# Eight-core transformer layer: head projections one step ahead, SBUF mapped anew, residual loads on another queue

**Trace summary.** How to read it: one execution, slowest core, us unless ns; L and a number is a source line. 1 busy time by engine, 2 the same in 40 slices (tenths; PEclk the granted TensorE clock), 3 DMA queues, 4 the chain that set the end, 5 groups by cost and what they waited for, 6 DMA issues and landing times.

```text
span 2753.9 us, 33948 instructions; the slowest of 8 cores (2697.4 to 2753.9 us)
## 1 busy us (share of the span) xinstructions
PE 2166.9 (79%) x11172; PEld 1073.2 (39%) x11172; DVE 795.0 (29%) x1215; ACT 780.7 (28%) x855; POOL 418.3 (15%) x683
## 2 busy tenths in 40 slices
PE   6989979796534845666677999999999999999751
PEld 6745434342112322222233444444444554444320
DVE  4422122001422144555553030212124222310123
ACT  3225112120123433555543213131312441212010
POOL 2123000002323000000012011111011320000324
PEclk9999989998767976777799989999999999999986
DMA  9979967889986499622245928473426885667797
GB/s 230 174 200 234 186 206 151 258 216 263 329 237 154 79 114 118 114 57 57 47 69 83 177 58 136 109 129 95 86 100 222 241 270 189 229 233 285 243 343 238
DMA packets 158833, 479.12 MB, mean 174 GB/s; under 512 B 15408, under 2 KB 37696, under 8 KB 143824
## 3 DMA queue, kind: packets, MB, share of 16 engines
q0 software_dynamic: 48336, 249.90, 45.3%
q1 hardware_dynamic: 110336, 227.05, 24.8%
HBM read 481.30 MB, written 174.06 MB: 238 GB/s over the span
## 4 chain that ended last, share of the span: by engine, by line
PE 57%; DMA 15%; DVE 7%; issue 6%; SPq 6%; ACT 3%; POOL 3%; another core or an unknown queue 2%; DVEq 0%; POOLq 0%; ACTq 0%
PE PS L381 15%; PE PS L526 9%; PE PS L514 8%; PE PS L315 6%; PE PS L337 4%; DMA xps<-xq 4%; PE PS L413 4%; PE PK L261 3%; DMA xq<-x 3%; SPq L1307 2%; SPq L1343 2%; PE PS L402 2%; DMA st<-hss 2%; PE PS L450 2%
## 5 line engine op out<-in xcount | busy, mean ns | idle before, releaser
L381 PE MATMUL PS<-whole,st 128*128 x1872 | 450.5, 401 | 146.0 <-DMA st<-hss 88.8
L381 PEld LDWEIGHTS PS<-whole,st 128*128 128x128 bf16 x1872 | 189.6, 102 | 390.5 <-issue 207.9
L526 PE MATMUL PS<-mw,hM 128*128 128x512 bf16 x1024 | 241.2, 400 | 0.0
L514 PE MATMUL PS<-yT,mw 128*128 128x512 bf16 x1024 | 236.0, 395 | 6.0 <-DMA mw<-w 4.8
L315 PE MATMUL PS<-yT,ws 128*128 128x512 bf16 x1024 | 227.8, 384 | 3.0 <-DVE ct L642 3.0
L337 PE MATMUL PS<-ws,hT 128*128 128x512 bf16 x1024 | 225.1, 382 | 0.1
L957 ACT COPY ob<-PS 128x1024 f32<-128x1024 f32 x80 | 79.3, 991 | 454.7 <-PE PS L381 276.2
L526 PEld LDWEIGHTS PS<-mw,hM 128*128 128x128 bf16 x1024 | 105.1, 104 | 132.2 <-issue 24.3
L514 PEld LDWEIGHTS PS<-yT,mw 128*128 128x128 bf16 x1024 | 103.4, 102 | 136.1 <-issue 24.8
L557 DVE BATCH_NORM_STATS2 bst<-PS 128x6 f32<-128x512 f32 x64 | 41.4, 689 | 390.9 <-PE PS L481 390.9
L381 PE MATMUL PS<-whole,xp 128*128 x624 | 150.1, 384 | 4.7 <-issue 3.7
(11 more groups left out here) (157 smaller groups left out, 2397.2 us busy)
## 6 DMA issues: line engine op xcount, KB each, us to landing
st<-hss SPq DMA_DIRECT2D x76, 512.0 KB, 7.9
os<-ob SPq DMA_DIRECT2D x76, 512.0 KB, 6.6
whole<-wexp POOLq DMA_DIRECT2D x32, 1024.0 KB, 34.2
mw<-w POOLq DMA_DIRECT2D x32, 1024.0 KB, 13.8
wbs<-wexp POOLq DMA_DIRECT2D x32, 1024.0 KB, 15.2
whole<-wbs POOLq DMA_DIRECT2D x32, 1024.0 KB, 14.9
xss<-xp SPq DMA_DIRECT2D x38, 512.0 KB, 6.0
hss<-hq SPq DMA_DIRECT2D x76, 256.0 KB, 3.8
```

The costliest lines, as they stand in the source:

```text
L381: mm = pe.matmul(ps[:, hs(half)], src[:, half, cs(kk)], whole[:, bass.ds(v - wa, 1024)].bitcast(BF16), start=(kk == 0), stop=(kk == 7))
L514: mm = pe.matmul(ps[:, hs(half)], mw1[g // 2 % 4][:, kk, cs(2 * (g % 2) + half)], yT[:, kk, ts(t)], start=(kk == 0), stop=(kk == 7))
L526: pe.matmul(ps[:, hs(half)], hM[:, fc, cs(q)], mw2[fc // 8][:, fc % 8, hs(half)], start=(fc == 0), stop=False)
```

**Timings so far.**

| quantity | value |
| --- | --- |
| time, three runs | 2834.49, 3017.3, 2758.75 us (median 2834.49) |
| the profiled execution | 2755.63 us, span 2753.9 us on the slowest core |
| spans of the cores | 2697.4 to 2753.9 us |
| PE busy | 2166.9 us, 79% of the span |
| DVE busy | 795.0 us, 29% |
| ACT busy | 780.7 us, 28% |
| POOL busy | 418.3 us, 15% |
| chain that ended last | PE 57%, DMA 15%, DVE 7%, issue 6%, SyncE's queue 6% |
| HBM | 481.30 MB read, 174.06 MB written |

**Task.**

```python
def ffn(h):                                   # h [t, 1024]
    probs = softmax(h @ w_router.T)
    w, idx = top_k(probs, 2); w = w / w.sum(-1)
    # for each token and each of its two experts e:
    #   square(relu(h @ w1_stack[e].T)) @ w2_stack[e].T * w
    return square(relu(h @ ws1.T)) @ ws2.T + moe_out

def attn(x):
    q, k, v = split(x @ w_qkv.T)              # 16 heads of 64
    q_f = elu(q @ proj) + 1.0                 # proj [16, 64, 256]
    k_f = elu(k @ proj) + 1.0
    kv = einsum('bhnf,bhnd->bhfd', k_f, v)
    attn = einsum('bhnf,bhfd->bhnd', q_f, kv)
    z = 1.0 / (einsum('bhnf,bhf->bhn', q_f, k_f.sum(2)) + 1e-8)
    x = layernorm(x + (attn * z) @ w_out.T + b_out) * gamma + beta
    h = gelu(x @ w1.T + b1)                   # 4096 wide
    return layernorm(x + h @ w2.T + b2) * gamma + beta

x = x + 0.5 * ffn(layernorm(x))
x = x + attn(layernorm(x))
x = x + 0.5 * ffn(layernorm(x))
```

**Change tried.**

- Heads: the two projections of a step (keys, side 0; queries, side 1) are issued apart, one step ahead, between the feature matmuls; both go through the single PSUM bank PK[1], and ScalarE copies each by itself. The sums kv of all pairs are now in PK[0]. The ring of three PS tiles has no projections in it.
- SBUF: region P now holds the experts' weights of both feed-forwards, vv, att, wv and wout, and region Q the shared weights, the rows X, pair constants and MLP weights. ScalarE's wait for the stored x1 rows stands ahead of the heads and no longer ahead of the values.
- wv is narrowed to bfloat16 in DRAM early and loaded by SyncE after the last expert pass.
- GpSimd: the gathers of the second half of the columns are issued further ahead of LayerNorm's scales; the first MLP weights and wout are loaded before the heads, and the narrowed copies are issued three per block behind each block's loads, starting one block later.
- The loads of X leave SyncE's queue: each is issued on GpSimd's queue just before the gathers of its row, the first eight after the last fill's first matmuls. In the second feed-forward VectorE does the first six combines within the last fill.

```diff
--- before.py
+++ after.py
...
-    whole = at_("whole", [128, qb - pb + 65536], U8, offset=pb)
-    ro = (0, qb - pb)
+    whole = at_("whole", [128, 65536], U8, offset=pb)
     wa = pb
-    rb = (pb, qb)
-    sb = (qb, pb)
-    ws1 = [at_(f"ws1_{F}", [128, 8, 2 * D], BF16, offset=sb[F]) for F in range(2)]
-    ws2 = [at_(f"ws2_{F}", [128, 16, D], BF16, offset=sb[F] + 32768) for F in range(2)]
-    X = [[at_(f"X{F}_{j}", [128, D], F32, offset=sb[F] + 4096 * j) for j in range(NTILE)] for F in range(2)]
+    ws1 = [at_(f"ws1_{F}", [128, 8, 2 * D], BF16, offset=qb) for F in range(2)]
+    ws2 = [at_(f"ws2_{F}", [128, 16, D], BF16, offset=qb + 32768) for F in range(2)]
+    X = [[at_(f"X{F}_{j}", [128, D], F32, offset=qb + 4096 * j) for j in range(NTILE)] for F in range(2)]
     X0 = [at_(f"X0_{j}", [128, D], F32, offset=pb + 4096 * j) for j in range(NTILE)]
     hT = at_("hT", [128, 16, TAU], BF16, offset=wb)
     hq = [at_(f"hq{i}", [128, 2, 512], BF16, offset=wb + (8192, 10240, 24576)[i]) for i in range(3)]
...
-    wqk = [at_(f"wqk{i}", [128, 8, 256], BF16, offset=pb + 4096 * i) for i in range(3)]
-    wv = at_("wvs", [128, 8, D], BF16, offset=pb + 32768)
-    vv = at_("vv", [128, 8, NTILE, 2, 65], BF16, offset=qb)
-    att = [at_(f"att{p}", [128, T], BF16, offset=qb + 4160 * p) for p in range(8)]
-    wout = at_("wouts", [128, 8, D], BF16, offset=qb + 33280)
-    sa = qb + 49664
+    wqk = [at_(f"wqk{i}", [128, 8, 256], BF16, offset=pb + 53248 + 4096 * i) for i in range(3)]
+    vv = at_("vv", [128, 8, NTILE, 2, 65], BF16, offset=pb)
+    att = [at_(f"att{p}", [128, T], BF16, offset=pb + 4160 * p) for p in range(8)]
+    wv = at_("wvs", [128, 8, D], BF16, offset=pb + 36864)
+    wout = at_("wouts", [128, 8, D], BF16, offset=pb + 36864)
...
@@ -168,14 +166,14 @@
     ee = [at_(f"ee{i}", [128, 2, 512], BF16, offset=wb + 24576 + 2048 * i) for i in range(4)]
     n2 = [at_(f"n2_{i}", [128, D], BF16, offset=wb + 2048 * i) for i in range(3)]
 
-    mw1 = [at_(f"mw1_{i}", [128, 8, 512], BF16, offset=pb + 8192 * i) for i in range(4)]
-    mw2 = [at_(f"mw2_{i}", [128, 8, D], BF16, offset=(pb + 32768 if i < 2 else qb) + 16384 * (i % 2))
+    mw1 = [at_(f"mw1_{i}", [128, 8, 512], BF16, offset=qb + 8192 * i) for i in range(4)]
+    mw2 = [at_(f"mw2_{i}", [128, 8, D], BF16, offset=(qb + 32768 if i < 2 else pb) + 16384 * (i % 2))
...
@@ -244,6 +242,12 @@
     st = lambda p, u: (st1 if p == 1 else st2)[u % 5]
     as_bf = lambda ps: ps[:, 0:512].bitcast(BF16)
     tile8 = lambda ap: ap.rearrange("p (c m) -> p c m", m=128)
+
+    def prior(n, side):
+
+        if side == 0 and 4 <= n:
+            return n, 1
+        return (n - 1, 0) if n - 1 < 32 else (n - 1, 1)
 
     def tensor(pe):
...
-        def project(i, t):
-            ps = bank(pe, ("proj", i, t))
-            for side, p in ((0, i), (1, i - 1)):
-                if 0 <= p < 8:
-                    if side == 0 and t == 0:
-                        pe.wait_ge(*at(f"wqk_in{p % 3}", p))
-                    for kk in range(NCH):
-                        mm = pe.matmul(ps[:, hs(side)], wqk[p % 3][:, kk, cs(1 - side)], yT[:, kk, ts(t)],
-                                       start=(kk == 0), stop=(kk == 7))
-            mm.then_inc(*up("proj_mm", (i, t)))
-
-        def feature(i, t):
-            n = 4 * i + t
-            pe.wait_ge(*at("kq", (i, t)))
...
+        def project(n, side):
+
+            i, t = divmod(n, 4)
+            p = i - side
+            if n > 35 or not 0 <= p < 8:
+                return
+            if side == 0 and t == 0:
+                pe.wait_ge(*at(f"wqk_in{p % 3}", p))
+            if n:
+                pe.wait_ge(*at("kq", prior(n, side)))
+            for kk in range(NCH):
+                mm = pe.matmul(PK[1][:], wqk[p % 3][:, kk, cs(1 - side)], yT[:, kk, ts(t)],
+                               start=(kk == 0), stop=(kk == 7))
+            mm.then_inc(*up("proj_mm", (n, side)))
+
+        def feature(n, q):
+            i, t = divmod(n, 4)
+            p, g = i - q // 2, q % 2
+            if n > 35 or not 0 <= p < 8:
+                return
+            if g == 0:
+                pe.wait_ge(*at("kq", (n, q // 2)))
                 if t == 0:
...
+                    pe.wait_ge(*at(f"pbd_in{p % 2}" if q < 2 else f"pst_in{p % 2}", p))
+            ps = bank(pe, ("f", n, q))
+            for u in range(2):
+                if q < 2:
+                    mm = pe.matmul(ps[:, hs(u)], kq[n % 2][:, 0, cs(2 * g + u)], pbd[p % 2][:], start=True, stop=True)
+                else:
+                    mm = pe.matmul(ps[:, hs(u)], pst[p % 2][64 * u:64 * u + 64, cs(g)],
+                                   kq[n % 2][64 * u:64 * u + 64, 1, :], start=True, stop=True)
+            mm.then_inc(*up("f_mm", (n, q)))
...
-                if t == 0 and i >= 2:
-                    pe.wait_ge(*at("kvst", i - 2))
+                if t == 0 and i >= 1:
+                    pe.wait_ge(*at("kvst", i - 1))
                 for q in range(4):
...
                     for fc in range(4):
-                        mm = pe.matmul(PK[i % 2][:, 65 * fc:65 * fc + 65], kf[n % 3][:, q, cs(fc)],
+                        mm = pe.matmul(PK[0][:, 65 * fc:65 * fc + 65], kf[n % 3][:, q, cs(fc)],
...
         def heads():
+            project(0, 0)
             for n in range(37):
-                if n < 36:
-                    project(n // 4, n % 4)
-                    feature(n // 4, n % 4)
+                feature(n, 0)
+                project(n + 1, 1)
+                feature(n, 1)
+                feature(n, 2)
+                project(n + 1, 0)
+                feature(n, 3)
...
@@ -730,6 +738,9 @@
                         index(1, 1)
                     elif q == 2:
                         slots(1)
+                if b == 3 and F == 1 and q:
+                    combine(1, 0, 2 * q - 2)
+                    combine(1, 0, 2 * q - 1)
...
-                    v.wait_ge(*at(f"xs{j}", ("X", F)))
+                    v.wait_ge(*at(f"xr{j % 8}", (F, j)))
                 v.scalar_tensor_tensor(x, buf[:], gt[k][:, j:j + 1], x, ALU.mult, ALU.add).then_inc(
...
                 fill(F, p)
                 if p < 2:
                     squares(F, p)
-            for j in range(16):
...
         def ln0():
             for b in range(5):
...
         def values(j):
-            if j == 0:
-                a.wait_ge(*at("x1_out", 15))
-                a.wait_ge(*at("x1_outa", 15))
             a.wait_ge(*at("v_mm", j))
...
         def heads():
+            def rows(n, side):
+                if n > 35 or not 0 <= n // 4 - side < 8:
+                    return
+                a.wait_ge(*at("proj_mm", (n, side)))
+                if n >= 2 and 0 <= (n - 2) // 4 - side:
+                    a.wait_ge(*at("f_mm", (n - 2, 2 * side + 1)))
+                a.copy(kq[n % 2][:, side, :], PK[1][:]).then_inc(*up("kq", (n, side)))
+
+            def feature(n, q):
+                i = n // 4
+                if n > 35 or (i == 8 and q < 2) or (i == 0 and q >= 2):
+                    return
+                a.wait_ge(*at("f_mm", (n, q)))
+                if q < 2 and n or q >= 2 and n > 4:
+                    a.wait_ge(*at("feat", (n - 1, q)))
+                a.activation(ee[q][:].rearrange("p a b -> p (a b)"), R.get(("f", n, q))[:], AF.Exp).then_inc(
+                    *up("e", (n, q)))
+
+            def weights(m):
...
+            a.wait_ge(*at("x1_out", 15))
+            a.wait_ge(*at("x1_outa", 15))
+            rows(0, 0)
             for n in range(37):
-                i, t = divmod(n, 4)
-                if n < 36:
-                    k = ("proj", i, t)
-                    a.wait_ge(*at("proj_mm", (i, t)))
-                    lo, hi = (0 if i < 8 else 1), (2 if i else 1)
-                    if n >= 2:
-                        a.wait_ge(*at("f_mm", (n - 2, 3 if n - 2 >= 4 else 1)))
-                    a.copy(kq[n % 2][:, lo:hi, :].rearrange("p a b -> p (a b)"),
-                           R.get(k)[:, 512 * lo:512 * hi]).then_inc(*up(*R.free(k, "kq", (i, t))))
-                if n < 36:
-                    for q in range(4):
-                        if (i == 8 and q < 2) or (i == 0 and q >= 2):
-                            continue
...
-                            *up("e", (n, q)))
+                feature(n, 0)
+                rows(n + 1, 1)
+                feature(n, 1)
+                feature(n, 2)
+                rows(n + 1, 0)
+                feature(n, 3)
                 if n >= 5:
...
+                    weights(n - 1)
...
                 *up("o_outa" if F else "x1_outa", j, 16))
 
+        def load_x(F, j):
+            if j % 8 == 0:
+                g.wait_ge(*(at("f2_mm", (F, 3, 3)) if j else at("f1_mm", (F, 3, 7))))
+                for k in range(2):
+                    g.wait_ge(*at(f"xq{k}", ("store", F, j + 6 + k)))
+            g.dma_start(out=X[F][j][:], in_=d_xp[cs(j), :]).then_inc(*up(f"xr{j % 8}", (F, j), 16))
+
         def fetch(F, part, j):
```

(124 more changed lines are left out.)

15 lines of the change are left out of this document (removed).

**Predicted.** A serial chain of projection and copy was taken to bound the heads, no engine. Terms 105 + 20 + 50 + 20 = 195 us took 2756 to 2561 us; as they overlap, 2575 us was forecast, range 2500 to 2670.

**Outcome.** New time over old: 0.9426, so faster.

The kernel after ran in 2604.71 us in its profiled execution, against 2755.63 us before; the ratio of the times is 0.9426, 95% interval 0.9343 to 0.9508. (The medians over all repeats, 2701.48 and 2805.99 us, hold executions with one die at a lower clock; ratios here leave those out.)

What follows compares the result with a forecast made beforehand.

Steps and rivals of the forecast that it cites:

- the pace of the heads' steps: Attention heads: a step falls from 13.5 us to about 10 us, for 28 full and 8 half steps some 105 us less.
- the waits for weights: Heads: the 34.0 us wait for pbd stood behind 12 MB, now 8 MB stand ahead, worth about 20 us.
- the values: Before the heads: values follow block by block, their 61.5 us of matmuls overlapping the gathers; 50 us expected.
- the X loads: Last expert pass: 16 loads of 512 KB on GpSimd's queue start earlier and block nothing; 10 us per pass, 20 in all.
- the chain of projection and copy: Heads: ACT waits 57.5 us for the projection, then PE 30.3 us for its copy; issued a step ahead, both leave the chain.
- its floor, 8.5 us a step: Heads: PE's work per step; one PSUM bank, the ring's order and DVE's turns keep the new step above it.
- a 19.08 us load: Last expert pass: one st load in the chain, sharing SyncE's queue with the X loads.
- The strongest case for slower: X loads delay gathers past the pass in both FFNs, narrowed copies starve heads' weights at seven blocks: 2830 us; slower 0.02.

**Why the prediction was right, and which of its terms were off.**

The forecast was 2575 us (2500 to 2670) from 2756 us; the profiled execution took 2604.71 us, and the ratio of the times is 0.9426 (0.9343 to 0.9508). The main cause is the one that was named: in the new heads projection, its copy to bfloat16 and the features no longer stand one behind the other in a step of the heads. The heads' stage went from 457.9 to 334.6 us, which is 123.3 of the 149.9 us that the median span lost. Term by term: the pace of the heads' steps gave 134 us where 105 were forecast, the waits for weights cost 10.7 us where 20 were to be gained, the values gave 27.6 us for 50, the X loads about 8 for 20, and the start lost 9.1 us, which was not forecast. The sum of the terms, 195 us, was lowered to 181; 151 were measured.

- **Heads, forecast 105 us, with the waits for weights another 20.** With the new heads alone in the kernel before, the stage took 349.3 us, 108.6 us less. With the old heads alone in the kernel after, it took 429.5 us, 94.9 us more than the full change. So the heads' new order is the main cause, shown from both sides. That 125 us were forecast and 123.3 measured is luck: the steps without waits for weights shrank from 429.4 to 295.4 us, by 134 us, and the quicker pace ran into the weights, whose wait grew from 28.5 to 39.2 us (to 55.0 without the new order of loads). The forecast had a full step at about 10 us; it took 8.6 us, against 13.7 before.
- **What in the steps was removed.** The forecast named the chain of projection and copy. On core 0 PE's wait for the copy ahead of the key features fell from 42.1 to 2.0 us. The largest wait was another, and the forecast had no term for it: 67.4 us at the query features, for VectorE to free a tile of the PSUM ring. It fell to 28.2 us. The new order of issue and the projection's own bank came together in every run, so how the gain divides between them is open.
- **Why the steps shrank further than forecast.** The forecast took its floor, 8.5 us a step, from PE at the clock that PE had then. With fewer idle gaps the granted clock rose from 0.75 to 0.96 and a matmul took 18% less time (125.25 us for 645 before, 105.33 us for 662 after), so PE's floor went down. VectorE is then the nearest bound: it was busy 119.1 us in 140 us of the heads, 85%, against 59% before. That it is the bound is argued from these shares and from PE's waits for it.
- **The wait for the heads' weights.** The forecast counted 8 MB ahead of the third pair's pbd, the first loads of the heads, where 12 MB had stood. That wait did shrink, from 18 to 35 us to nothing on four cores and 8 to 11 us on the others. It missed the next pair's wqk, behind 6 MB of shared weights' copies: 31.0 us on core 0. With those copies moved to the end and 3 MB there instead, the wait fell from a median of 39.2 us to 4.8 us and the stage from 334.6 to 301.0 us. At the old pace of the steps, with the old heads in the kernel after, the changed order leaves no wait at all.
- **Values, forecast 50 us, measured 27.6 (158.2 to 130.6 us).** This is the term that was mis-sized. It added up two remedies of the same wait: value copies that need not wait for the x1 stores, and gathers issued further ahead so that these rows are stored sooner. With the first undone alone the stretch took 134.6 us, with the second undone alone 132.5 us, against 130.6. It also took the matmuls of the values as hidden under the gathers. They are not: on core 0 the last gather is issued at 829.3 us and the first value matmul starts at 831.6 us, and the 75.8 us from there to the heads are 59.9 us of value matmuls and the transposes between them.
- **X loads, forecast 10 us in each feed-forward.** The second gained: putting them back on SyncE's queue, with VectorE's early combines, took its last pass from 114.0 to 122.2 us. The first gained nothing, 130.5 and 130.7 us. The forecast said that the loads start earlier on GpSimd's queue. In the first feed-forward the fill ahead of the pass has the DMA busy all the time with float32 expert weights (share 1.00), and the first X load lands only when the pass has begun; in the second the share was 0.66 without the X loads, and five of the eight early loads land in the fill. The forecast also took the queue for the cause of a 19.08 us load; that pass has the DMA at 0.96 with either queue.
- **Not forecast: 9.1 us lost at the start.** The bfloat16 copy of wv is issued ahead of the first gathers of token rows for the experts. It lands at 179.5 us, and the first gather, issued at 144.4 us, lands at 180.0 us, 35.6 us later. Without the copy the first expert matmul came at 174.5 instead of 185.5 us. The forecast had no term for what stands behind this copy in its queue.
- **The strongest case for slower** (X loads past the pass in both feed-forwards, weights short at each of seven blocks) did not come: TensorE waited for weights at two or three places, not at seven, and the last gathers begin as early as before (56.5 and 55.4 us of tail). How its 2830 us are added up the forecast does not say.

The Trainium skill's page "DMA: Bandwidth & Descriptors" says in its section "Two DMAs through the same engine are not ordered" that within one queue of one DMA engine descriptors start in order, though they overlap. The wait that shrank from 39.2 to 4.8 us when 3 MB less stood ahead agrees with it, as does the gather that landed 0.5 us after the copy of wv issued ahead of it.

**What to carry to other kernels.**

When a pipeline's steps get quicker, everything that was loaded just in time becomes late: take each load's landing time against the new pace, not against the old one. Two changes that remove the same wait are worth that wait once; ask for each what the other leaves. And a copy that nobody waits for still has a price where it is issued: look at what stands behind it in its queue. Moving a load to an earlier stage helps only if the DMA has time to spare there.

**What the runs showed of the hardware.**

- TensorE's granted clock was 0.75 of 2.4 GHz in a part of the heads where PE was busy 125.3 of 200 us, with waits of up to 2.4 us between its matmuls, and 0.96 where it was busy 105.3 of 140 us. The second is close to the upper of its two levels (1.2 and 2.4 GHz). Removing waits paid twice: the projection's matmuls averaged 398 to 399 ns of pipelined time instead of 415 to 417, the attention's 403 to 428 instead of 586. The Trainium skill's page "TensorE: Matmul & The Clock Gate", section "What's actually happening", has it that the default state is throttled and that activity releases the throttle; these stretches agree.
- The DMA can be full and yet nobody late: with its share at 1.00 in parts of the heads in both kernels, the order of the bytes decided between 39.2 and 4.8 us of waiting.
- A load issued earlier gains only if the DMA has room there: of the eight X loads issued in a fill, none landed in it where the DMA's share had been 1.00 without them, and five where it had been 0.66.
